# Output product between the Q and V products, gate product last, and VectorE's short chains placed between the links of its long chain

### Which function is being tuned?

```python
xn = layernorm(x)
key, value, query = xn @ Wk.T + bk, xn @ Wv.T + bv, xn @ Wq.T + bq
kp = tanh(key @ Wkp.T + bkp) * phase_scale
qp = tanh(query @ Wqp.T + bqp) * phase_scale
# sums run within chunks of 64 rows
ret = cumsum(value * cos(kp)) * cos(qp) + cumsum(value * sin(kp)) * sin(qp)
s = xn + layernorm(ret / sqrt(D)) @ Wo.T + bo
# per chunk of 128 rows: signs of mean(xn) @ hyperplanes give expert e1,
# e2 is e1 with the bit of the smallest |projection| flipped
g = silu(0.5 * (xn @ expert[e1] + xn @ expert[e2]))
out = x + s * g
```

### What was edited?

On TensorE the output product of half chunk n - 5 now stands between Q and V of step n, and the gate product is the last of its step. On VectorE half chunk n - 5 (not n - 6) is closed in step n, so the loop has two steps fewer. The gate's chain, the statistics of the output norm, the row statistics (`bn`) and the normalisation (`xn_half`) were run whole at the end of the step; they are cut into pieces that stand between the links of the bind, phase and output chains, each waiting only for its own predecessor. `gate_1` to `gate_8` are the lines of `gate_logic`, and `gate_products` keeps the product while `gate_sums` takes the reduction. No operation is added or taken out.

```diff
-LAST = NSTEP + 7
+LAST = NSTEP + 5
...
+            def out_product(hc):
+
+                if 0 <= hc < NHC:
+                    if hc > 0:
+                        t.wait_ge(v_att, hc)
+                    h, k = (hc % 4) // 2, hc % 2
+                    t.wait_ge(v_ret, 4 * (hc // 4) + 4)
+                    for f in range(NJ):
...
+                    i.then_inc(p_O, 1)
+
...
+                        if nm == "wcq":
+                            out_product(n - 5)
+                else:
+                    out_product(n - 5)
...
                 if n % 4 == 3 and tt + 1 < NT:
                     gate(tt + 1)
-                hc = n - 5
-                if 0 <= hc < NHC:
...
+            def bn_half(c, k):
+                v.wait_ge(d_x[c % NX], 16 * (c // NX + 1))
+                return own.inc(v.bn_stats(out=bst[:, k * 6:k * 6 + 6],
+                                          in_=xb[c % NX][:, k * 512:k * 512 + 512]))
+
+            def bn_join(c, at):
+                own.wait_for(at)
+                own.tell(v.bn_aggr(out=mv[:, 2 * c:2 * c + 2], in_=bst[:]), v_bn, c + 1)
...
+                if gated:
+                    at_g = gate_1(tt)
+                if c_st is not None:
+                    v.wait_ge(p_st, c_st + 1)
+                    if c_st > 0:
+                        v.wait_ge(g_rs, c_st)
+                    at_s = own.tell(v.tensor_copy(out=stt_c[:, 0:2], in_=S_ps[:, 0:2]),
+                                    v_stat, c_st + 1)
+                if c_bn is not None:
+                    bn_half(c_bn, 0)
+                if binds:
+                    v.wait_ge(v_vt, m + 1)
+                    at_a = own.inc(v.tensor_tensor_scan(out=w1, data0=mask[:], data1=w1,
+                                                        initial=0.0, op0=ALU.mult, op1=ALU.add))
+                if gated:
+                    at_g = gate_2(at_g)
+                if c_st is not None:
+                    own.wait_for(at_s)
+                    at_s = own.inc(v.tensor_tensor(out=stt_c[:, 2:3], in0=stt_c[:, 0:1],
+                                                   in1=stt_c[:, 0:1], op=ALU.mult))
+                if c_bn is not None:
+                    at_b = bn_half(c_bn, 1)
+                if binds:
+                    own.wait_for(at_a)
                     own.tell(v.tensor_tensor(out=w4, in0=w4, in1=t4[:, :, 1, :], op=ALU.mult),
                              v_mq, m + 1)
+                if gated:
+                    at_g = gate_3(at_g)
+                if c_st is not None:
+                    own.wait_for(at_s)
+                    at_s = own.inc(v.scalar_tensor_tensor(out=stt_c[:, 3:4], in0=stt_c[:, 2:3],
+                                                          scalar=-1.0 / D, in1=stt_c[:, 1:2],
+                                                          op0=ALU.mult, op1=ALU.add))
+                if c_bn is not None:
+                    bn_join(c_bn, at_b)
+                if binds:
                     if m % 4 == 0 and m >= 8:
                         v.wait_ge(p_O, 4 * (m // 4 - 2) + 4)
                         v.wait_ge(a_sq, 2 * (m // 4 - 2) + 2)
                         v.wait_ge(p_st, 2 * (m // 4 - 2) + 2)
-                    own.wait()
+                    v.wait_ge(v_mq, m + 1)
                     f0 = 2 * (m % 4) * ROWS
                     own.tell(v.tensor_tensor(out=retT[(m // 4) % 2][:, f0:f0 + 512],
                                              in0=w4[:, 0, :], in1=w4[:, 1, :], op=ALU.add),
                              v_ret, m + 1)
-                if n < NSTEP:
+                if gated:
+                    at_g = gate_4(at_g)
+                if c_st is not None:
+                    own.wait_for(at_s)
+                    own.tell(v.tensor_scalar(out=stt_c[:, 4:5], in0=stt_c[:, 3:4],
+                                             scalar1=1.0 / D, scalar2=D * EPS,
+                                             op0=ALU.mult, op1=ALU.add), v_var, c_st + 1)
+                if phases:
 
                     v.wait_ge(a_u, 2 * n + 2)
                     if n > 0:
                         v.wait_ge(v_ret, n)
-                    own.inc(v.tensor_scalar(out=w1, in0=u_b, scalar1=MAGIC, scalar2=MAGIC,
-                                            op0=ALU.add, op1=ALU.subtract))
-                    own.wait()
+                    at_k = own.inc(v.tensor_scalar(out=w1, in0=u_b, scalar1=MAGIC,
+                                                   scalar2=MAGIC, op0=ALU.add,
+                                                   op1=ALU.subtract))
+                if gated:
+                    at_g = gate_5(at_g)
+                if n + 5 < 4 * NT:
+                    xn_half(n + 5)
+                if phases:
+                    own.wait_for(at_k)
                     own.tell(v.tensor_tensor(out=w1, in0=w1, in1=u_b, op=ALU.subtract),
                              v_r, n + 1)
                 if n == 0:
                     wo_centred()
                 if n == 2:
                     out_bias()
-                c = chunk_of_stats(n)
-                if c is not None:
...
-                hc = n - 6
-                if 0 <= hc < NHC:
+
+                hc = n - 5
+                last = 0 <= hc < NHC
+                if last:
                     c, k, b = hc // 2, hc % 2, hc % 2
                     y = yb[:, b * 512:b * 512 + 512]
                     xs = xb[c % NX][:, k * 512:k * 512 + 512]
                     if hc >= 2:
                         v.wait_ge(d_out[b], 16 * (hc // 2))
-                    own.wait()
-                    own.inc(v.scalar_tensor_tensor(out=y, in0=xs, scalar=rstd[:, c:c + 1],
-                                                   in1=bo_b[:, k * 512:k * 512 + 512],
-                                                   op0=ALU.mult, op1=ALU.add))
+                    at_y = own.inc(v.scalar_tensor_tensor(
+                        out=y, in0=xs, scalar=rstd[:, c:c + 1],
+                        in1=bo_b[:, k * 512:k * 512 + 512], op0=ALU.mult, op1=ALU.add))
+                if gated:
+                    at_g = gate_6(at_g)
+                if n % 4 == 3 and tt + 1 < NT:
+                    at_g = gate_products(tt + 1)
+                if last:
                     v.wait_ge(p_O, hc + 1)
                     v.wait_ge(g_rs, c + 1)
-                    own.wait()
+                    own.wait_for(at_y)
                     own.tell(v.scalar_tensor_tensor(out=y, in0=O_ps[:, :], scalar=rs[:, c:c + 1],
                                                     in1=y, op0=ALU.mult, op1=ALU.add),
                              v_att, hc + 1)
+                if gated:
+                    at_g = gate_7(at_g)
+                if n % 4 == 3 and tt + 1 < NT:
+                    own.wait_for(at_g)
+                    gate_sums(tt + 1)
+                if last:
                     v.wait_ge(a_silu, hc + 1)
-                    own.wait()
+                    v.wait_ge(v_att, hc + 1)
                     own.tell(v.scalar_tensor_tensor(out=y, in0=y, scalar=murs[:, c:c + 1],
                                                     in1=gb[:, b * 512:b * 512 + 512],
                                                     op0=ALU.subtract, op1=ALU.mult),
                              v_sg, hc + 1)
-                    own.wait()
+                if gated:
+                    gate_8(at_g, tt)
+                if last:
+                    v.wait_ge(v_sg, hc + 1)
                     own.tell(v.tensor_tensor(out=y, in0=y, in1=xs, op=ALU.add), v_out, hc + 1)
-                if n % 4 == 3 and tt + 1 < NT:
-                    gate_products(tt + 1)
-                if n % 4 == 0 and n > 0 and tt < NT:
-                    gate_logic(tt)
-                if n % 2 == 0 and (n + 6) // 2 < NC:
-                    bn((n + 6) // 2)
-                if n + 5 < 4 * NT:
-                    xn_half(n + 5)
...
```

More of the change, by code:

```diff
@@ L44, in inc @@
         self.last = (self.sem, self.n)
+        return self.last
     def tell(self, inst, sem, value):
@@ L48, in tell, with wait_for @@
         self.last = (sem, value)
+        return self.last
+    def wait_for(self, at):
+        self.eng.wait_ge(at[0], at[1])
     def wait(self):
@@ L414, in tensor_program @@
             t.wait_ge(a_fold, 32)
+            def out_product(hc):
[5 more added lines that the diff above has]
+                    for f in range(NJ):
+                        i = t.matmul(O_ps[:, :],
+                                     retT[(hc // 4) % 2][:, f * ROWS + h * 128:
+                                                         f * ROWS + (h + 1) * 128],
+                                     W["wo"][:, f * D + k * 512:f * D + (k + 1) * 512],
+                                     start=(f == 0), stop=(f == NJ - 1))
+                    i.then_inc(p_O, 1)
             for n in range(LAST):
@@ L583, in vector_program @@
             own = Own(v, v_own)
+            def bn_half(c, k):
[5 more added lines that the diff above has]
```

(70 more changed lines are left out.)

### What does the profiler show before the change?

One profiled execution on the slowest core, in us unless ns is written; L12 is line 12 of the kernel. 1 busy time (PEld: TensorE's weight loads), 2 busy tenths in 40 slices (PEclk: granted clock), 3 DMA queues, 4 the chain that ended last, 5 costly groups with the idle time before them and its releaser, 6 DMA issues.

```text
span 1143.0 us, 18472 instructions; the slowest of 8 cores (1129.8 to 1143.0 us)
## 1 busy us (share of the span) xinstructions
PE 874.3 (76%) x5736; PEld 554.1 (48%) x5736; DVE 848.8 (74%) x1316; ACT 567.0 (50%) x1345; POOL 269.2 (24%) x283
## 2 busy tenths in 40 slices
PE   2998568887778778777877788787787777788765
PEld 1445445555445555455544455454555454555421
DVE  3117888788887878687887878787878878777863
ACT  2224466555545556455545555555545455555420
POOL 4000102232322313132323213122323232121210
PEclk9899789899999989899889989899989999998997
DMA  8999807989998999989998999999997999899993
GB/s 139 176 253 164 170 7 122 168 151 175 167 174 158 168 168 185 173 131 181 169 175 147 172 174 174 168 151 175 176 177 135 179 161 179 148 162 171 169 176 85
DMA packets 36095, 184.29 MB, mean 161 GB/s; under 512 B 4384, under 2 KB 4512, under 8 KB 18976
## 3 DMA queue, kind: packets, MB, share of 16 engines
q0 software_dynamic: 21456, 148.91, 81.3%
q1 hardware_dynamic: 14544, 34.22, 9.4%
HBM read 311.04 MB, written 16.78 MB: 287 GB/s over the span
## 4 chain that ended last, share of the span: by engine, by line
DVE 42%; PE 27%; ACT 14%; issue 10%; DMA 5%; DVEq 2%; ACTq 0%; POOL 0%; SPq 0%; POOLq 0%
PE O_ps L491 8%; DVE work L806 7%; PE K_ps L449 6%; ACT work L546 6%; ACT work L554 5%; DVE yb L844 4%; DVE work L803 4%; DVE yb L838 4%; PE Q_ps L449 4%; DVE work L784 3%; DMA ew<-ew,idx 3%; ACT xnT L513 3%; DVE yb L849 3%; DVE yb L854 2%; DVE work L776 2%
## 5 line engine op out<-in xcount | busy, mean ns | idle before, releaser
L476 PE MATMUL E_ps<-ew,xnT 128*128 128x512 bf16 x1024 | 235.1, 383 | 12.2 <-DMA ew<-ew,idx 12.0
L315 POOL DMA_INDIRECT ew<-ew,idx x128 | 193.8, 1514 | 151.1 <-issue 65.5
L491 PE MATMUL O_ps<-wo_sb,retT 128*128 128x512 bf16 x512 | 146.5, 438 | 96.0 <-DVE yb L844 96.0
L546 ACT ACTIVATE work<-K_ps,bcol 128x256 f32<-128x256 f32 x128 | 53.7, 471 | 218.4 <-PE K_ps L449 218.0
L476 PEld LDWEIGHTS E_ps<-ew,xnT 128*128 128x128 bf16 x1024 | 100.4, 98 | 122.7 <-issue 17.4
L784 DVE TENSOR_TENSOR_SCAN work<-mask,work 128x1024 f32<-128x1024 bf16 x64 | 146.7, 2292 | 6.6
L272 POOL TENSOR_TENSOR ptmp<-mv,epsc 128x1 f32<-128x1 f32 x32 | 10.4, 326 | 579.3 <-DVE mv L591 579.2
L449 PE MATMUL Q_ps<-xnT,wcq_sb 128*128 128x256 bf16 x1024 | 141.3, 298 | 0.0
L491 PEld LDWEIGHTS O_ps<-wo_sb,retT 128*128 128x128 bf16 x512 | 52.6, 111 | 179.2 <-issue 144.4
L573 ACT ACTIVATE work<-work 128x1024 f32<-128x1024 f32 x64 | 67.7, 1057 | 137.8 <-DVE work L806 137.8
L449 PE MATMUL K_ps<-xnT,wck_sb 128*128 128x256 bf16 x1024 | 134.2, 289 | 0.0
(11 more groups left out here) (112 smaller groups left out, 1035.6 us busy)
## 6 DMA issues: line engine op xcount, KB each, us to landing
xb<-x SPq DMA_DIRECT2D x32, 512.0 KB, 20.2
out<-yb SPq DMA_DIRECT2D x64, 256.0 KB, 12.6
ew<-wkp POOLq DMA_DIRECT2D x2, 1024.0 KB, 12.4
wcq_sb<-wk POOLq DMA_DIRECT2D x4, 512.0 KB, 20.4
ew<-wqp POOLq DMA_DIRECT2D x2, 1024.0 KB, 34.3
work<-wq POOLq DMA_DIRECT2D x4, 512.0 KB, 44.7
ew<-wo POOLq DMA_DIRECT2D x4, 512.0 KB, 51.0
xb<-wo POOLq DMA_DIRECT2D x4, 512.0 KB, 59.6
```

Of the source, the lines that this page charges most:

```text
L315: g.indirect_dma_start(out=ew[k][:], out_offset=None, in_=ew_h, in_offset=IndirectOffsetOnAxis(idx[:, i % 16:i % 16 + 1], 0), element_offs ...
L476: i = t.matmul(E_ps[:, :], xnT_of(hc // 4, j, h), ew[q][:, j * 512:(j + 1) * 512], start=(ex == 0 and j == 0), stop=(ex == 1 and j == NJ - 1))
L491: i = t.matmul(O_ps[:, :], retT[(hc // 4) % 2][:, f * ROWS + h * 128: f * ROWS + (h + 1) * 128], W["wo"][:, f * D + k * 512:f * D + (k + 1 ...
L546: i = s.activation(out=u_b[:, w * 512 + f * ROWS:w * 512 + (f + 1) * ROWS], in_=bank[:, f * ROWS:(f + 1) * ROWS], func=AF.Tanh, bias=bcol[ ...
```

### How long did it take before?

| what | value |
| --- | --- |
| time, median of 3 (lowest to highest) | 1143.24 us (1139.92 to 1145.28) |
| profiled execution, time / span of its slowest core | 1144.8 / 1143.0 us |
| spans of the eight cores | 1129.8 to 1143.0 us |
| busy PE / PEld / DVE / ACT / POOL | 76 / 48 / 74 / 50 / 24% |
| chain of waits by engine | DVE 42%, PE 27%, ACT 14%, issue 10%, DMA 5% |
| DMA packets of the software queue, share of 16 engines' span | 81.3% (mean of all queues 161 GB/s) |
| DVE scan / L787 / L806 / one L776 / L803, mean | 2292 / 1226 / 1225 / 744 / 694 ns |
| DVE normalising half (L598) / statistics (L588, L589, L591), one each | 0.55 / 0.69, 0.68, 0.21 us |
| expert gather, issue to landing, median | 18.5 us |
| highest and usual GB/s of the slices in the loop | 185, and 150 to 180 |

### What was expected?

After the cut of the O_ps circle, DMA was taken as the nearest roof, at 13.9 us a step, taken as 14.1. Saving 1.4 us for 64 steps (90 us) and some 4 us at the end gave 1049 us, between 1010 and 1095.

### Faster or slower?

The edit saved 6.4% of the run time.

The changed kernel takes 1068.41 us (median of 4, 1065.12 to 1074.1) against 1141.58 us before (median of 4, 1138.35 to 1145.28). The ratio is 0.9363, with a 95% interval from 0.9309 to 0.9417. The prediction said 1049 us.

A forecast was written before the change was run, and what follows sets the result against it.

The forecast's parts named there:

- In the loop no engine is full: In the loop before the change, TensorE and VectorE are each busy about 12.3 us of a 15.5 us step.
- What sets the step is a circle: VectorE's O_ps read, output product, K and Q, tanh, phases, next read; TensorE waits 90.5 us for that read; change cuts it.
- The next circle, from bind through phases to cos: Loop after the change: 11.3 us with hand-overs, together 13.3 us with the added normalising, row statistics, and statistics and gate chain.
- DMA is the nearest roof: Loop's DMA, 0.95 busy at 166 GB/s, 2.57 MB per step; at 185 GB/s a step takes 13.9 us.
- the gain of 1.4 us a step: Loop step taken as 14.1 us instead of 15.5; 1.4 us for 64 steps gives 90 us.
- Some 4 us gained at the end: End of the kernel: the shorter loop saves some 4 us, on top of the loop's 90 us.
- The strongest way to the other side: DMA's 0.95 is real saturation and pieces ahead of phases delay the longer circle: 1150 us; chance of over 0.5% slower 0.03.

### Why was the prediction right or wrong?

The main cause of the measured gain: VectorE's chains, run whole, took 14.1 us of its own time in each step, since every link waits for the one before. (Its own time is the step less the idle times of over 0.15 us, in the middle of the loop, where the step was 15.7 us.) With short independent pieces between the links it takes 12.2 us. The step then fell until the expert gathers bound it, at 14.6 us. With VectorE's new order alone, and TensorE's as before the change, the kernel took 1069.18 us, and 1068.41 with both; with VectorE's new order and a wait of every instruction for the one straight ahead it took 1139.28 us, no less than before. And with half the bytes in each gather after the sixth the changed kernel took 927.53 us.

- "In the loop no engine is full", with VectorE busy 12.3 of 15.5 us. This step failed, though the total came out inside the range. The figure is busy time and leaves out the gaps between dependent links, which do not show as a wait for another engine. In the trace before, VectorE's idle times of over 0.15 us are 1.7 us a step in the middle of the loop, so it was taken up for some 14.1 of 15.7 us. It was nearly full.
- What sets the step is a circle from VectorE's read of O_ps through the output product, K, Q and the phases to the next read, and the change cuts it. Half right. The circle is there: TensorE's new order alone brought 48 us, with 1091.15 us. But with VectorE's new order and half gathers the same circle, uncut, turns in 13.1 us. With whole gathers and a wait at every one of VectorE's links, in the same order, the step was 15.8 us and TensorE waited 141.6 us for that read from 200 to 1000 us. So what made the circle as long as 15.7 us was for the most part VectorE waiting for itself.
- The filled gaps were not a term of the sum at all. The next circle, from bind through phases to cos, was put at 13.3 us by adding the short pieces at their full durations (0.55, 0.8 and 0.7 us). With half gathers the step is 12.2 to 12.3 us and VectorE waits next to nothing for other engines (0.05 us a step); it is full, and this circle is not the limit. A piece between two links fills a gap of about 0.11 us and overlaps its neighbours by about 0.08 us on either side, so a tiny one is nearly free and one of 0.68 us costs some 0.4. The Trainium skill, page "VectorE: DVE Perf Modes", section "The DRAIN you can't avoid", found of eight copies in a row that a semaphore after each costs nothing extra. The Trainium skill, page "VectorE: DVE Perf Modes", section "Rules for kernel authors", advises for chained operations to lower their number and not that of semaphores. If that held here, the kernel with a wait at every link would have equalled the one without; 1139.28 against 1069.18 us says otherwise for this stream, and the measurement decides.
- DMA is the nearest roof, with a step of 13.9 us at the 185 GB/s of the best slice. The mechanism was right, and it carried the forecast: the DMA share is 1.02 in every window of the loop, and TensorE waits 147.2 us for gathers. The size was 5% short where the gathers bind: the middle step is 14.63 us, since the rate there is 178 to 183 GB/s and not 185, and a step lands 2.62 MB (two gathers of 128 x 4096 bf16, 0.26 MB of x, 0.26 MB of output) and not 2.57. That the gain of 1.4 us a step came close to the measured mean of 1.31 is in part luck: in the middle of the loop it is 1.11 us, and the first 16 steps, in most of which the gathers don't bind yet, gained 1.9 each.
- What the roof is made of stays open in part. A step moves an estimated 4.72 MB in memory, since a gather reads fp32 (each of the 122 halved gathers lowered the bytes read by 1.05 MB); in 14.63 us that is an estimated 323 GB/s. The Trainium skill, page "DMA: Bandwidth & Descriptors", section "Where 436 GB/s comes from", puts one core's share of the memory at about 358 GB/s. The trace is consistent with it, 10% below. With half gathers the same number of packets, 36094, went through in 925.7 us, so the number of packets is not the limit. No run here tells a limit of the memory from one of bytes in the DMA engines themselves.
- Some 4 us gained at the end for the loop of two steps fewer. Wrong sign: after the last scan came 59.2 us in place of 52.2. The saving is real where gathers don't bind: 48.7 us with TensorE's new order alone, and with half gathers 35.7 before the change and 30.9 after. In the changed kernel the steps left over wait for gathers that are queued behind each other (25.0 us of such waits after the last scan, 12.0 before). The 94 us of the forecast against 74.5 in the traces are made up so: 90 - 82.3 = 8 us in the loop, 1 at the start and 4 + 7 = 11 at the end.
- The strongest way to the other side, that DMA's 0.95 is real saturation and the pieces delay the longer circle: the pieces did not. TensorE's wait for the read of O_ps is 0.3 us on the whole page, and that for gate sums is 6.8 us. And at a share of 0.95 DMA was not the limit: the kernel before with half gathers took 1129.68 us, 1% less.

### What carries over to other kernels?

Before calling an in-order engine free, take its waits for others from its time, not its busy share from 100%: what is left between is gaps between dependent instructions, and short independent work put there costs less than it lasts. Two changes that each shorten a step don't add up when a third limit lies close below; work out that floor first (bytes per step over the rate of a whole window, not of the best slice), and test it by halving the bytes. A part that seems worthless beside a floor can be worth much once the floor is moved: TensorE's new order on top of VectorE's brought 1 us with whole gathers and 54 with half of each gather's bytes (981.09 to 927.53 us). A mean over all steps mixes stretches with different limits; read a limit from the stretch where it binds.

### What did the runs show of the hardware that was not expected?

- VectorE starts an instruction that waits for its predecessor's semaphore about 0.11 us after that one's end in the profile, and one that waits for nothing about 0.08 us before it. In the middle of the loop a step has 19.75 VectorE instructions. Before the change 13.6 of them start after such a short gap and 4.7 before the end of the one ahead; after it 4.8 and 13.9. The sum, some 0.19 us for each of 9 instructions, is nearly all of the 1.9 us by which VectorE's own run fell; with TensorE's order left alone it was worth 70 us of 1139, some 10 of which may belong to the new places.
- With the DMA share at 1.02, the median gather took 38.4 us from issue to landing instead of 18.5, at 183 in place of 166 GB/s in the window from 600 to 800 us. The kernel with TensorE's new order alone also ran at a share of 0.98 to 1.01 and 171 to 179 GB/s in the windows from 200 to 1000 us, with a landing of 18.3 us, and TensorE waited for no gather in them: the share alone does not tell whether the queue is the limit, the waits and the time to landing do.
- With half the bytes in each gather TensorE's granted clock was 0.97 to 0.98 in the loop's windows, between 0.91 and 0.95 with whole ones (shares of the higher of its two levels, 2.4 GHz). TensorE was busy for 183.06 of 200 us from 600 to 800 us there, against 164.92. What the clock contributed to the 927.53 us of the changed kernel with half gathers was not measured by itself; VectorE, which is full there, has the same instruction durations as before (a scan has a median of 2292 ns in both).
